# Row-statistics steps moved from VectorE to GpSimd, and VectorE's and ScalarE's order changed in the middle of a step

## The edit

The two short operations at the end of `stats` (minus the mean, variance plus epsilon) leave VectorE. GpSimd adds the epsilon with a constant tile, multiplies by the mean, and puts the sign in at a later operation; for the statistics "1" and "3" this is one more operation. The variance plus epsilon in `row_scales` is now made inside one operation. `scales` moves from the end of the step (ahead of `xlA`, the low half of the next step's normalized rows) to after the low halves of Z1, and so do the two residual additions of M0. ScalarE's wait for `scales` moves from M0 to M1. Z0g1's low half comes before the choice chain, S1m0's low half after five marks instead of seven, S1m1's after six instead of eight. On ScalarE, S1m0's high half goes ahead of the exponential and the row split, S1m1's after them.

```diff
 # ScalarE, step
                     norm(c, "2", x[slot(c)], xnY)
-                    rows_split(c, "2", xnY, xhY)
+                if B:
+                    high("S1m0", b, hh[:, 0, :], ACT.Relu)
                 if B or E_:
                     act.wait_ge(shift_ready, val(b, 1, 1))
                     nc.scalar.activation(ch["ex"][:, :, :], ch["key"][:, :, :], ACT.Exp).then_inc(exp_ready, 1)
-                if B:
-                    for m in range(2):
-                        high(f"S1m{m}", b, hh[:, m, :], ACT.Relu)
+                if C_:
+                    rows_split(c, "2", xnY, xhY)
+                if B:
+                    high("S1m1", b, hh[:, 1, :], ACT.Relu)
...
                 if A:
-                    act.wait_ge(scale_ready, val(a, 1, 1))
                     for q in range(2):
                         conv_out("M0", a, q, dsc[slot(a)][:, 0, :])
...
                 if C_:
+                    act.wait_ge(scale_ready, val(c, 1, 1))
                     conv_out("M1", c, 0, dsc[slot(c)][:, 2, :])
 # VectorE, stats
                 ins.then_inc(mv_ready[q], 1)
-                dve.wait_ge(mv_ready[q], val(n, 1, 1))
-                V.tensor_scalar(vp[q][:, 12:16], mv[q][:, :, 0], -1.0, None, ALU.mult)
-                V.tensor_scalar(vp[q][:, 0:T], mv[q][:, :, 1], LN_EPS, None, ALU.add).then_inc(var_ready[q], 1)
 # VectorE, step
                     low("Z0g0", a, flat(ZlA, 0), flat(ZhA, 0).bitcast(fp32))
-                go()
-                go()
                 if A:
                     low("Z0g1", a, flat(ZlA, 1), flat(ZhA, 1).bitcast(fp32))
                 go()
...
                     low("S1m1", b, hl[:, 1, :], hh[:, 1, :].bitcast(fp32), ALU.max)
+                go()
+                go()
                 if D_:
                     row_scales(d)
...
-                if A:
-                    for q in range(2):
-                        residual(a, "M0", q)
                 if B:
                     low("E1e0", b, hl[:, 2, :], hh[:, 2, :].bitcast(fp32), ALU.max)
...
                         low(f"Z1g{q}", c, flat(ZlY, q), flat(ZhY, q).bitcast(fp32))
+                if A:
+                    for q in range(2):
+                        residual(a, "M0", q)
+                    scales(a)
...
                 if starts(k):
-                    scales(nxt)
                     rows_low(nxt, "0", xnA, xhA, xlA)
 # GpSimd, power
-                per = 2 if q == "0" else 1
-                pool.wait_ge(var_ready[q], val(n, per, per))
+                pool.wait_ge(mv_ready[q], val(n, 1, 1))
+                G.tensor_tensor(vp[q][:, 0:T], mv[q][:, :, 1], ln_eps[:, :], ALU.add).then_inc(var_ready[q], 1)
+                pool.wait_ge(var_ready[q], val(n, 1, 1))
+                if cols > T:
+                    pool.wait_ge(deg_shifted, val(n, 1, 1))
                 G.tensor_tensor(rs[q][:, 0:cols], vp[q][:, 0:cols], minus_half[:, 0:cols], ALU.pow).then_inc(pow_ready[q], 1)
                 pool.wait_ge(pow_ready[q], val(n, 1, 1))
                 if q not in rows_sc:
-                    G.tensor_tensor(rs[q][:, 12:16], vp[q][:, 12:16], rs[q][:, 0:T], ALU.mult).then_inc(rstd_ready[q], 1)
+                    G.tensor_tensor(rs[q][:, 12:16], mv[q][:, :, 0], rs[q][:, 0:T], ALU.mult).then_inc(nb_steps[q], 1)
+                    pool.wait_ge(nb_steps[q], val(n, 1, 1))
+                    G.tensor_tensor(rs[q][:, 12:16], rs[q][:, 12:16], minus_ones[:, 0:T], ALU.mult).then_inc(rstd_ready[q], 1)
                     return
```

More of the change, by code:

```diff
@@ L123, in build @@
         minus_half = keep("minus_half", [P, 16])
+        ln_eps = keep("ln_eps", [P, T])
         warm = keep("warm", [P, 1])
@@ L237, in build @@
         deg_ready = sem("deg_ready")
+        deg_shifted = sem("deg_shifted")
         var_ready = {q: sem("var_ready" + q) for q in "0123"}
@@ L240, in build @@
         xn_ready = {q: sem("xn_ready" + q) for q in "0123"}
-        nb_steps = {q: sem("scale_steps" + q) for q in "02"}
+        nb_steps = {q: sem("scale_steps" + q) for q in "0123"}
         rows_hi, rows_lo = {q: sem("rows_hi" + q) for q in "02"}, {q: sem("rows_lo" + q) for q in "02"}
@@ L811, in degree_factors @@
                 V.tensor_scalar(nz[:, :], dz[:, :], -1.0, 1.0, ALU.mult, ALU.add)
-                V.tensor_scalar(vp["0"][:, 8:12], deg[:, :], 1.0, DEG_EPS, ALU.add, ALU.add).then_inc(var_ready["0"], 1)
+                V.tensor_scalar(vp["0"][:, 8:12], deg[:, :], 1.0, DEG_EPS, ALU.add, ALU.add).then_inc(deg_shifted, 1)
             def scales(n):
@@ L1021, in row_scales @@
                     dve.wait_ge(scattered[s], scatter_value(n))
-                V.tensor_tensor(pay[s][:, :, D + 3:D + 4], vp["3"][:, 0:T].unsqueeze(2), rs["3"][:, 0:T].unsqueeze(2), ALU.mult).then_inc(row_scaled, 1)
+                V.scalar_tensor_tensor(out=pay[s][:, :, D + 3:D + 4], in0=mv["3"][:, :, 1:2], scalar=LN_EPS, in1=rs["3"][:, 0:T].unsqueeze(2),
+                                       op0=ALU.add, op1=ALU.mult).then_inc(row_scaled, 1)
                 V.tensor_copy(pay[s][:, :, D + 4:D + 5], mv["3"][:, :, 0:1])
@@ L1134, in _ @@
             V.memset(minus_half[:, :], -0.5)
+            V.memset(ln_eps[:, :], LN_EPS)
             V.memset(ch["lg"][:, :, :], KEY_FLOOR)
@@ L1161, in _ @@
             degree_factors(first)
-            scales(first)
             fold(0)
@@ L1283, in power @@
                     weight = dsc[slot(n)][:, 1, :]
-                G.tensor_tensor(rs[q][:, 12:16], vp[q][:, 12:16], rs[q][:, 0:T], ALU.mult).then_inc(nb_steps[q], 1)
+                G.tensor_tensor(rs[q][:, 12:16], mv[q][:, :, 0], rs[q][:, 0:T], ALU.mult).then_inc(nb_steps[q], 1)
                 pool.wait_ge(nb_steps[q], val(n, 2, 1))
                 G.tensor_tensor(rows_sc[q][:, 0:T], rs[q][:, 0:T], weight, ALU.mult)
-                G.tensor_scalar(rs[q][:, 12:16], rs[q][:, 12:16], LIFT, None, ALU.add).then_inc(nb_steps[q], 1)
+                G.tensor_scalar(rs[q][:, 12:16], rs[q][:, 12:16], -1.0, LIFT, ALU.mult, ALU.add).then_inc(nb_steps[q], 1)
                 pool.wait_ge(nb_steps[q], val(n, 2, 2))
```

## The computation

```
x = x + relu(Dinv A Dinv (layernorm(x) W + b))            # layer 0: neighbour sum ("gnn")
x = x + shared(ln(x)) + sum of 2 of 4 experts(ln(x))      # shared: 256-256-128-256, experts: 256-128-64-256
x = x + relu(D'inv (A + I) D'inv (layernorm(x) W' + b'))  # layer 1: neighbour sum
t = layernorm(x); x = x + sum of 2 of 8 experts(t)              # each expert 256-256-256 with gelu
D = row sums of A;  layernorm(x) = (x - mean) / sqrt(var + 1e-5)
```

## Baseline

| what | value |
|---|---|
| time, median (profiled execution) | 1944.0 us (1943.31 us) |
| span of the trace | 1941.5 us |
| PE, DVE, ACT, POOL busy, whole span | 92%, 73%, 63%, 53% |
| PE busy, 200 to 1250 us | 1006.97 of 1050.00 us |
| DVE busy, 200 to 1250 us | 928.05 of 1050.00 us |
| granted clock, 200 to 1250 us | 0.99 |
| marks 6 and 7 of the choice chain in one step (L881 to L888) | 723.25 to 723.89 us |

### One profiled run, no edit

The page is one execution under the profiler, slowest core; times in us unless marked ns, Lnnn a source line. Parts: engine busy times, 40 slices in busy tenths (PEclk is TensorE's granted clock), DMA queues, the critical chain, the costliest instruction groups (busy, mean ns, idle before and its releaser), DMA issues. The chain is left out here.

```text
span 1941.5 us, 44004 instructions
## 1 busy us (share of the span) xinstructions
PE 1790.9 (92%) x12967; PEld 1650.4 (85%) x12968; DVE 1424.7 (73%) x4507; ACT 1222.8 (63%) x2553; POOL 1036.5 (53%) x1152
## 2 busy tenths in 40 slices
PE   4799999999999999999999999975999999999997
PEld 3688888888888888888888888862899999999997
DVE  5688898889898889888889898868555555333332
ACT  3567767676767676767666767552566656555554
POOL 2322556455555565545555655436344444777777
PEclk8899999999999999999999999985999999999999
DMA  4301112211121112111211221033344345677775
GB/s 115 81 1 44 45 45 67 67 45 45 55 79 45 46 58 76 45 46 62 71 46 45 65 68 34 23 132 99 112 130 129 121 126 149 120 130 122 127 129 68
DMA packets 125289, 151.26 MB, mean 78 GB/s; under 512 B 17904, under 2 KB 112667, under 8 KB 125085
## 3 DMA queue, kind: packets, MB, share of 16 engines
q1 hardware_dynamic: 84902, 79.92, 15.2%
q0 software_dynamic: 38784, 67.82, 14.4%
q10 hardware_dynamic: 1402, 1.08, 0.2%
HBM read 76.69 MB, written 74.15 MB: 78 GB/s over the span
## 5 line engine op out<-in xcount | busy, mean ns | idle before, releaser
L1274 POOL TENSOR_TENSOR rs<-vp,minus_half 128x4 f32<-128x4 f32 (+1 forms) x128 | 172.3, 1346 | 544.1 <-DVE vp L803 438.1
L1317 POOL DMA_INDIRECT routed<-pay,idx x248 | 273.2, 1102 | 87.3 <-issue 86.7
L1350 POOL DMA_INDIRECT out<-ysb,isel x136 | 211.3, 1554 | 68.7 <-issue 50.4
L1227 DVE TENSOR_TENSOR hTl<-bank,hTh 128x512 fp32r<-128x512 f32 x136 | 94.1, 692 | 201.4 <-ACT hTh L714 201.4
L1347 POOL DMA_INDIRECT out<-ysb,isel x136 | 133.2, 979 | 171.7 <-DVE ysb L1237 148.8
L714 ACT ACTIVATE hTh<-bank 128x512 fp32r<-128x512 f32 x136 | 81.2, 597 | 221.6 <-PE bank L1602 221.6
L1378 PE MATMUL bank<-xThB,w0h 128*128 128x512 f32 x384 | 163.2, 425 | 22.9 <-DVE hl L757 22.8
L794 DVE BATCH_NORM_STATS2 st<-x 128x6 f32<-128x256 f32 x512 | 178.8, 412 | 2.2 <-DMA x<-in_x 2.0
L1221 DVE SCALAR_TENSOR_TENSOR gTl<-bank,gTh 128x512 fp32r<-128x512 f32 x136 | 94.1, 692 | 98.4 <-ACT gTh L704 98.4
L1378 PE MATMUL bank<-w1h,gTh 128*128 x544 | 165.7, 305 | 0.4
L1380 PE MATMUL bank<-w1h,gTl 128*128 x544 | 154.6, 284 | 0.0
(11 more groups left out here) (263 smaller groups left out, 6631.5 us busy)
## 6 DMA issues: line engine op xcount, KB each, us to landing
g<-routed SPq DMA_DIRECT2D x272, 130.5 KB, 2.4
adj<-in_adj SPq DMA_DIRECT2D x31, 512.0 KB, 4.9
x<-in_x SPq DMA_DIRECT2D x31, 512.0 KB, 4.2
out<-ysb,isel POOLq DMA_INDIRECT x272, 3.5
routed<-cst SPq DMA_DIRECT2D x32, 130.5 KB, 5.2
routed<-pay,idx POOLq DMA_INDIRECT x256, 4.6
w1l<-in_w SPq DMA_DIRECT2D x16, 256.0 KB, 5.8
adj<-in_adj ACTq DMA_DIRECT2D x1, 512.0 KB, 5.0
```

What stands on the lines that cost most here:

```text
L1274: G.tensor_tensor(rs[q][:, 0:cols], vp[q][:, 0:cols], minus_half[:, 0:cols], ALU.pow).then_inc(pow_ready[q], 1)
L1317: G.indirect_dma_start(out=routed[i], out_offset=bass.IndirectOffsetOnAxis(ap=idx[s][:, i, t:t + 1], axis=0), in_=pay[s][:, t, :], in_offs ...
L1350: G.indirect_dma_start(out=out, out_offset=at, in_=ysb[q][:, i, :], in_offset=None, bounds_check=TOK - 1, oob_is_err=False, compute_op=ALU ...
```

## Forecast, written ahead of the run

The prediction took TensorE to set stage one's pace, with VectorE's nearly gapless work limiting the gain to 0.7 us a step. Over 32 steps that is 22 us, giving 1922 us, range 1907 to 1937.

## Timing with the edit

Run time went down by 1.5%.

The time fell from 1944.3 us to 1914.7 us (four runs each, 1908.8 to 1920.5 after). The ratio is 0.9845, with a 95% interval of 0.9816 to 0.9875: 29.6 us less.

What follows compares the result with a forecast made beforehand.

Steps and rivals of the forecast that it cites:

- The prediction's opening: Stage one: TensorE sets the pace, with two regular waits a step, 20.4 us for a low half and 13.1 us for xlA.
- the earlier low half of S1m0 removes TensorE's wait for bank 2: At E1e0: S1m0's low half frees bank 2 some 0.96 us earlier, so the 0.97 us wait nearly goes.
- the prediction's sum: Whole kernel: 0.7 us saved in each of 32 steps is 22 us, giving 1922 us.
- TensorE can't keep all of it: VectorE, step start to E1e3's low half: hardly a gap, so the step shrinks by about 0.7 us, not 0.97.
- The step taken as 0.7 us: VectorE up to E1e3's low half: 0.35 us ScalarE wait and about 0.5 gained, about 0.15 lost.
- priced at 0.16 us: VectorE's removed operations: about 0.16 us a pair, being overlapped; three pairs gain about 0.5 us.
- GpSimd finish 0.1 to 0.2 us earlier: GpSimd ahead of xlA: it finishes only 0.1 to 0.2 us earlier, and xlA's wait is expected to stay.
- the 0.15 forecast: VectorE before E1e3's low half: the moved scale products lose about 0.15 us a step.
- The rival that VectorE would reach E1e3's low half, EP1's operand, later than before: At EP1: VectorE later and GpSimd's longer chains delaying xlA make TensorE wait, about 1950 us; chance of slower 0.04.
- xlA would meet GpSimd's identity sum and its wait stay: At xlA: with L818 gone, xlA meets GpSimd's L1302; the 13.1 us wait stays; its going would add 15 us.

## Looking back

### Why the prediction was right in direction and range, and 7 us short

The prediction was 1922 us (1907 to 1937), faster; measured were 1914.7 us.

**The main cause is VectorE's work in the loop that sets the step, and foremost the short statistics operations taken off it.** A step goes round through VectorE, from the low half xlA of one pair to E1e3's low half and the next pair's statistics, then through GpSimd's power -0.5 and its identity sums, and back to xlA, whose end follows the end of those sums (by 1.15 us in the step shown before, 1.08 us in the one after). In one step this loop took 38.29 us before (25.85 to the end of E1e3's low half, 12.44 from there to the end of xlA) and 37.20 us after (25.05 and 12.15); the medians of 30 steps are 25.93 and 12.44 before, 25.05 and 12.14 after. With the statistics operations moved alone the kernel took 1925.7 us, 18.7 of the 29.6 us; with all of the change but them it took 1938.1 us, some 8 to 9 us less than the kernel before beside it.

In the median step the statistics operations are worth 0.81 us alone and 0.83 on top of the rest, the new order 0.01 alone and 0.23 on top of the rest, and the moved scale products and residual additions 0.20 to 0.40, by the runs with and without them; in all 1.24 us. Why the last of these helps is not shown. The prediction's opening, that TensorE sets the pace, did not hold: TensorE, busy in 96% of the stretch before, had its regular waits for low halves as a result of this loop. Its part in the loop is at E1e3, whose high half, and with it VectorE's low half, can come late: that gap was 0.38 us in the median step before, 0.67 with the statistics operations moved alone and none after.

**That the earlier low half of S1m0 removes TensorE's wait for bank 2: right, but not the gain by itself.** The wait fell from 20.4 to 1.1 us. With the new order alone it fell too, from 23.8 to 8.2 us in the whole trace, and the kernel took 1943.7 us, 2 to 3 us less than before, because the loop was as long as before (38.37 us a step) and TensorE waited for another result of VectorE, 11.6 instead of 3.5 us. With the rest of the change in place the order was worth 9 to 13 us: without it the kernel took 1927.4 us, at a ratio to the kernel before of 0.9889 instead of 0.9845. The traces show 0.23 us a step of that, about 7 us, where VectorE waited 0.38 us ahead of E1e3's low half; the two ratios' intervals are too wide to tell 7 from 9 us. That the mean wait, 0.76 us, was close to the 0.7 us a step of the prediction's sum was a coincidence.

**That TensorE can't keep all of it, because VectorE has hardly a gap: right, and it was the better half of the prediction.** The step taken as 0.7 us is the term that was mis-sized; the median step shrank by 1.24 us, from 38.38 to 37.14. A pair of statistics operations was priced at 0.16 us, the length of one, but with the wait for the aggregate ahead of it the pair took 0.27 to 0.28 us: three pairs are 0.8 us, not 0.5. The fourth pair, in the statistics of the next pair of graphs, was left out of the sum; it stands ahead of GpSimd's power, on the second leg of the loop, which shrank by 0.29 us. The prediction had GpSimd finish 0.1 to 0.2 us earlier, and counted from E1e3's low half it finished 0.22 us earlier, but this did not enter the sum. The moved scale products cost 0.18 us, about the 0.15 forecast. The rival that VectorE would reach E1e3's low half, EP1's operand, later than before did not come: it ended 0.80 us earlier after xlA.

**That xlA would meet GpSimd's identity sum and its wait stay: right.** xlA took 1.95 to 2.02 us instead of 1.21, and TensorE's wait for it is still 8.2 of 13.1 us. With the identity sums moved out of its way xlA took 1.23 us and the wait was gone, though the kernel then took 1996.6 us, since the sums held another VectorE operation. The price that the scale products had (1.25 us for four numbers) was therefore mostly handed on to xlA, not saved. The Trainium skill, in "SBUF — State Buffer", section "Who interferes with whom", says that a VectorE operation with two SBUF inputs contends with a GpSimd operation that reads SBUF, and that whichever starts first holds the other up wholly; the trace agrees, with 2.02 us beside L1309.

**Not in the prediction: the clock, and luck.** Of the 1.24 us a step, 37 us in 30 steps, the profiled execution shows 21.3 us between the second and the last xlA (1155.2 us before, 1133.9 us after), 0.71 us a step. Stretches of TensorE at 1.2 instead of 2.4 GHz account for most of the difference: the clock's loss, summed from 60 to 1200 us, was 31.8 instead of 17.0 us, 14.8 us more, and from 200 us on a step after the change with one such stretch of 3.4 us took 38.1 to 38.3 us instead of 36.8 to 37.2 (leaving out the steps with a wait ahead of L1496, one in four). With the step taken as 1.24 us, the prediction's own sum over 32 steps would have given 1904 us, below its range. That the forecast came within 7 us is thus in part luck: a term taken too small and a loss that it did not have nearly cancelled. These figures are of one execution each; of the four after, the shortest, 1908.8 us, had a mean granted clock of 0.963, the longest, 1920.5 us and the one profiled, 0.959.

### What to carry to other kernels

When the busiest engine waits a little in several places, look for the loop that makes all these waits, across engines: an order that removes one wait moves it, and work taken off the loop shortens the step even where the waits stay. Price a short operation from the start of its predecessor to the start of its successor, with the wait ahead of it, not by its own length. Where GpSimd and VectorE both work on SBUF, moving one of the two colliding operations decides only who is hit next: before moving, look at what stands on VectorE at the new time.

### What was unexpected of the hardware

A held VectorE operation shows no wait in the trace, only a longer duration, and it can be held through more than one GpSimd operation: the cast of 8 numbers a partition, 0.17 us alone, took 3.20 us with GpSimd's identity sums moved beside it, outlasted L1304 and L1305, which followed each other without a gap, and ended ahead of L1307. In 25 of the 32 steps it took 3.0 to 3.2 us and ended 0.04 us behind L1305; in the other seven, where the sums did not follow beside it, it took 0.17 to 0.19 us. One thing stays open: by the records the cast begins 0.64 us ahead of L1304, while GpSimd's L1324 runs, beside which it takes 0.17 us in the changed kernel.

TensorE's clock fell in a loop in which it was busy 98% of the time. Granted clock in the step shown above (columns: stretch in us, length, busy us of PE, PEld, DVE, ACT and POOL, clock, DMA share, GB/s):

```profile
735.00:741.00 6.00, 5.65 (x50) 5.41 (x49) 4.58 (x6) 5.38 (x11) 4.77 (x4) 1.00 0.00 1
741.00:742.00 1.00, 0.86 (x5) 0.87 (x6) 1.00 (x3) 0.33 (x1) 0.00 (x0) 0.68 0.03 8
742.00:743.00 1.00, 1.00 (x6) 1.00 (x6) 1.00 (x3) 0.00 (x0) 0.00 (x0) 0.50 0.00 0
743.00:744.00 1.00, 1.00 (x7) 1.00 (x6) 1.00 (x4) 0.09 (x1) 0.00 (x0) 0.50 0.07 16
744.00:745.00 1.00, 1.00 (x8) 1.00 (x8) 0.85 (x7) 0.51 (x1) 0.20 (x1) 0.61 0.00 0
745.00:750.00 5.00, 5.00 (x35) 4.52 (x34) 4.45 (x19) 3.54 (x8) 3.85 (x10) 1.00 0.00 0
```

Ahead of the fall lie 16 matmuls of 8 columns (from 737.88), eight transposes and the wait of 0.49 us for xlA; the clock then stood at 1.2 GHz for some 3 us. From 200 to 1200 us the clock fell 8 times before and 11 times after, three of these for 6 to 7 us. It isn't the wait for xlA alone: of the 11, six stand at a wait for xlA of 0.37 to 0.49 us, the other five at or shortly behind a wait of 1.5 to 2.0 us ahead of the 8-column matmuls (L1496), and before the change it is four and four. With GpSimd's identity sums moved ahead, so that the wait for xlA was gone, the clock's loss was 37.0 us, and 12 of 17 falls stand at or shortly behind the waits of up to 2.6 us for S2's low half. Why the faster kernel had more falls wasn't settled.
